# A three-norm decoder block in float32: probabilities and the folded matrix M split in place in PSUM, first norm on another engine

**Profiler page.** How to read it: one execution, slowest core, us unless ns; L and a number is a source line. 1 busy time by engine, 2 the same in 40 slices (tenths; PEclk the granted TensorE clock), 3 DMA queues, 4 the chain that set the end, 5 groups by cost and what they waited for, 6 DMA issues and landing times.

```text
span 2830.5 us, 53621 instructions
## 1 busy us (share of the span) xinstructions
PE 2480.9 (88%) x16002; PEld 2200.2 (78%) x16002; DVE 2368.7 (84%) x4828; ACT 1598.4 (56%) x5058; POOL 1435.1 (51%) x1120
## 2 busy tenths in 40 slices
PE   3898989989898998989989898998988989889895
PEld 3787778788787887778877787887878877878785
DVE  6779888898888978889798888878889788887975
ACT  2384663747557475563746647475574745638463
POOL 5264453645546364464645536355464644636441
PEclk8899999999999999999999999999999999999997
DMA  5011121112212021121211212022120211211100
GB/s 188 17 57 49 53 97 46 68 38 76 75 46 82 29 84 61 53 83 49 70 47 53 97 46 76 30 76 75 46 87 34 76 60 53 90 46 62 52 31 30
DMA packets 51348, 175.99 MB, mean 62 GB/s; under 512 B 5024, under 2 KB 5152, under 8 KB 46752
## 3 DMA queue, kind: packets, MB, share of 16 engines
q1 hardware_dynamic: 51104, 172.70, 17.4%
HBM read 139.13 MB, written 33.55 MB: 61 GB/s over the span
## 4 chain that ended last, share of the span: by engine, by line
PE 30%; DVE 23%; issue 20%; POOL 17%; ACT 8%; DMA 1%; POOLq 1%; DVEq 0%; ACTq 0%; SPq 0%
PE bank L344 7%; PE bank L346 7%; PE bank L345 7%; POOL e_buf L998 5%; POOL c_part L956 4%; DVE xa L1246 2%; POOL yr L1019 2%; PE bank L488 2%; DVE t_part L1196 2%; DVE xd_part L1146 2%; PE bank L446 2%; DVE xd_part L1152 2%; PE bank L397 2%; POOL xn_part L982 2%; ACT e_buf L682 2%
## 5 line engine op out<-in xcount | busy, mean ns | idle before, releaser
L760 ACT ACTIVATE e_buf<-bank,qmin 128x64 f32<-128x64 f32 x1024 | 311.7, 333 | 165.5 <-DVE e_buf L1323 165.5
L344 PE MATMUL bank<-ct_part,t_part 128*128 128x256 f32 x1024 | 316.3, 309 | 84.9 <-DVE t_part L1196 84.9
L344 PE MATMUL bank<-m_part,t_part 128*128 128x256 f32 x1024 | 313.3, 306 | 48.8 <-DVE t_part L1370 48.1
L998 POOL TENSOR_TENSOR e_buf<-e_buf,qrden 128x512 f32<-128x512 f32 x256 | 269.7, 1057 | 103.7 <-DVE qrden L1338 97.7
L346 PE MATMUL bank<-ct_part,t_part 128*128 128x256 f32 x1024 | 297.7, 291 | 0.0
L345 PE MATMUL bank<-ct_part,t_part 128*128 128x256 f32 x1024 | 297.0, 290 | 0.0
L346 PE MATMUL bank<-m_part,t_part 128*128 128x256 f32 x1024 | 289.0, 282 | 0.0
L345 PE MATMUL bank<-m_part,t_part 128*128 128x256 f32 x1024 | 288.7, 282 | 0.0
L693 ACT ACTIVATE t_part<-bank 128x512 fp32r<-128x512 f32 x256 | 149.9, 599 | 238.6 <-PE bank L346 224.7
L344 PEld LDWEIGHTS bank<-ct_part,t_part 128*128 128x128 f32 x1024 | 202.6, 198 | 95.3 <-DVE t_part L1196 72.5
L943 POOL TENSOR_TENSOR xt_part<-raw,xt_part 128x512 fp32r<-128x512 f32 x128 | 169.3, 1327 | 190.7 <-DVE xd_part L1152 129.6
(11 more groups left out here) (165 smaller groups left out, 8594.4 us busy)
## 6 DMA issues: line engine op xcount, KB each, us to landing
raw<-in_xt SPq DMA_DIRECT2D x64, 512.0 KB, 3.5
raw<-in_ctx SPq DMA_DIRECT2D x64, 512.0 KB, 4.6
xa<-in_x SPq DMA_DIRECT2D x64, 512.0 KB, 3.7
raw<-in_ctxt SPq DMA_DIRECT2D x64, 512.0 KB, 3.3
out<-x SPq DMA_DIRECT2D x32, 1024.0 KB, 3.8
vb<-in_bv_v SPq DMA_DIRECT2D x1, 1024.0 KB, 7.9
x<-in_bt SPq DMA_DIRECT2D x1, 1024.0 KB, 8.7
x<-in_art SPq DMA_DIRECT2D x1, 544.0 KB, 7.8
```

The lines of the kernel that those rows point to most:

```text
L344: mm(dst, stat(HI), mov(HI), start=first, stop=False)
L760: one = activation(e_buf[:, o + h * LD:o + (h + 1) * LD], bank("q", s)[:, h * LD:(h + 1) * LD], ACT.Exp, bias=qmin[:, s % 2, h:h + 1], sca ...
L998: tt(v, v, qrden[:, n % 2, :].unsqueeze(2).to_broadcast([P, LH, LD]), ALU.mult).then_inc(q_norm, 1)
```

**Old kernel.**

| what | value |
|---|---|
| time, median of 3 runs (range) | 2829.09 us (2826.98 to 2831.16) |
| span of the profiled execution | 2830.5 us |
| TensorE matmul busy | 2480.9 us, 88% |
| VectorE busy | 2368.7 us, 84% |
| ScalarE busy | 1598.4 us, 56% |
| GpSimd busy | 1435.1 us, 51% |
| chain that ended last | TensorE 30%, VectorE 23%, issue 20%, GpSimd 17%, ScalarE 8% |

**Task.**

```python
x = layernorm(x + attn(x))          # 4 heads of 512: sigmoid(4 * scale * q k^T), causal; q, k, v are x times sign vectors
x = layernorm(x + xattn(x, ctx))    # linear attention over 256 "channels": softmaxed keys and queries, 8 heads of 64
x = layernorm(x + ffn(x))           # 4 experts of rank 16, top 2

def attn(x):                        # per head
    return where(causal, sigmoid(4 * scale * Q @ K.T), 0) @ V
def xattn(q, ctx):                  # per head
    context = softmax(Wk ctx, -1) @ (Wv ctx).T
    out = Wo @ (context.T @ softmax(Wq q, -2) * scale) + bo
    return out / norm(out) * g * 16
```

**Change tried.** Three places are changed. The sum of M and bias stays in its PSUM bank, and the bank is freed by the low part instead of by the sum. The tanh is written in place in bank 4, `probs` scales and masks it there, the high part moves from VectorE to ScalarE, and the bank is freed by the low part instead of by the tanh; `av` waits for that release. The first norm moves from VectorE to ScalarE as eight `Identity` activations. The places of these steps in the engines' lists move too.

```diff
             def tanh(i, h):
                 act.wait_ge(*full(i, "qk", h))
-                if not (isinstance(i, int) and i == 0 and h == 0):
-                    act.wait_ge(prob_ready, i * H + h)
                 src = bank("qk", h)
-                activation(prob[:, 0:2, :].rearrange("p a t -> p (a t)"), src[:, 0:T], ACT.Tanh,
-                           scale=2.0 * HD ** -0.5)
-                activation(prob[:, 2, :], src[:, T + P:2 * T], ACT.Tanh,
-                           scale=2.0 * HD ** -0.5).then_inc(bank_free[bank_of("qk", h)], 1)
+                activation(src[:, 0:T], src[:, 0:T], ACT.Tanh, scale=2.0 * HD ** -0.5)
+                activation(src[:, T:T + P], src[:, T + P:2 * T], ACT.Tanh,
+                           scale=2.0 * HD ** -0.5).then_inc(tanh_done, 1)
+
+            def prob_hi_part(i, h):
+                act.wait_ge(prob_made, i * H + h + 1)
+                if h > 0:
+                    act.wait_ge(*full(i, "av", h - 1, 1))
+                activation(prob_part[:, HI, :, :].rearrange("p a t -> p (a t)"), bank("qk", h)[:, 0:T + P],
+                           ACT.Copy).then_inc(prob_hi, 1)
...
+            def x1_norm(i, c):
+                if c == 0:
+                    act.wait_ge(ln_nmr[0], i + 1)
+                cols = slice(c * 512, (c + 1) * 512)
+                for t in range(CT_):
+                    activation(xa[:, t, cols], xa[:, t, cols], ACT.Identity, bias=nmr[:, 0, t:t + 1],
+                               scale=rstd[:, 0, t:t + 1]).then_inc(ln_done[0], 1)
...
                 g_scale(i, 1)
                 tanh(i, 3)
                 xv_split_hi(i, 3)
+                prob_hi_part(i, 3)
                 gt_copy(i, 1)
...
                 exp_keys(i, 3, [1, 2, 3])
+                x1_norm(i, 0)
                 et_hi_parts(i, 3, 0)
                 x1_split_hi(i, 0)
                 g_scale(i, 2)
+                x1_norm(i, 1)
                 et_hi_parts(i, 3, 1)
                 et_hi_parts(i, 3, 2)
+                x1_split_hi(i, 1)
                 gt_copy(i, 2)
                 q_exps(i, 0)
                 et_hi_parts(i, 3, 3)
-                x1_split_hi(i, 1)
+                x1_norm(i, 2)
...
             def probs(i, h):
-                dve.wait_ge(*freed(i, "qk", h))
-                v.scalar_tensor_tensor(prob[:], prob[:], 1.0, halfmask[:], ALU.add,
-                                       ALU.mult).then_inc(prob_step, 1)
-                dve.wait_ge(prob_step, i * 2 * H + 2 * h + 1)
-                if h > 0:
-                    dve.wait_ge(*full(i, "av", h - 1, 1))
-                v.tensor_copy(prob_part[:, HI, :, :], prob[:]).then_inc(prob_step, 1)
-                dve.wait_ge(prob_step, i * 2 * H + 2 * h + 2)
-                v.tensor_tensor(prob_part[:, LO, :, :], prob[:], prob_part[:, HI, :, :].bitcast(F32),
-                                ALU.subtract).then_inc(prob_ready, 1)
+                dve.wait_ge(tanh_done, i * H + h + 1)
+                p3 = bank("qk", h)[:, 0:T + P].rearrange("p (a t) -> p a t", a=3)
+                v.scalar_tensor_tensor(p3, p3, 1.0, halfmask[:], ALU.add, ALU.mult).then_inc(prob_made, 1)
+
+            def prob_lo_part(i, h):
+                dve.wait_ge(prob_hi, i * H + h + 1)
+                v.tensor_tensor(prob_part[:, LO, :, :].rearrange("p a t -> p (a t)"), bank("qk", h)[:, 0:T + P],
+                                prob_part[:, HI, :, :].rearrange("p a t -> p (a t)").bitcast(F32),
+                                ALU.subtract).then_inc(bank_free[bank_of("qk", h)], 1)
...
             def m_add(i, h):
                 dve.wait_ge(*full(i, "mt", h, 2))
-                v.tensor_tensor(msum, bank("mt", h, 2)[:, 0:T], bo8[:],
-                                ALU.add).then_inc(bank_free[bank_of("mt", h)], 1)
+                m = bank("mt", h, 2)[:, 0:T]
+                v.tensor_tensor(m, m, bo8[:], ALU.add).then_inc(m_made, 1)
             def m_lo_part(i, h):
                 dve.wait_ge(m_hi, i * OT_ + h + 1)
-                v.tensor_tensor(m_part[:, h, LO, :], msum, m_part[:, h, HI, :].bitcast(F32),
-                                ALU.subtract).then_inc(m_lo, 1)
+                v.tensor_tensor(m_part[:, h, LO, :], bank("mt", h, 2)[:, 0:T], m_part[:, h, HI, :].bitcast(F32),
+                                ALU.subtract).then_inc(bank_free[bank_of("mt", h)], 1)
...
+                probs(i, 1)
                 et_lo_parts(i, 0, 2)
+                prob_lo_part(i, 1)
                 et_lo_parts(i, 0, 3)
-                probs(i, 1)
...
                 probs(i, 2)
                 et_lo_parts(i, 1, 2)
+                prob_lo_part(i, 2)
                 et_lo_parts(i, 1, 3)
...
                 probs(i, 3)
                 for c in range(CH):
                     key_min(i, 2, c)
+                    if c == 0:
+                        prob_lo_part(i, 3)
...
+                m_lo_part(i, 1)
                 if ffn:
                     ffn_add(i, 7)
-                m_lo_part(i, 1)
...
                 ln_finish(i, 0)
-                for c in range(CH):
-                    for t in range(CT_):
-                        ln_apply(xa, 0, t, slice(c * 512, (c + 1) * 512))
-                    if c == 0:
-                        et_lo_parts(i, 2, 3)
-                    elif c == 2:
-                        et_lo_parts(i, 3, 0)
+                et_lo_parts(i, 2, 3)
                 key_sum(i, 3)
+                et_lo_parts(i, 3, 0)
```

More of the change, by code:

```diff
@@ L140, in build @@
         xn_part = sb("xn_part", [P, 2, CT_, HD], F32R)
-        prob = sb("prob", [P, 3, P])
         prob_part = sb("prob_part", [P, 2, 3, P], F32R)
@@ L154, in build @@
         md = sb("md", [P, CT_, ARW])
-        msum = ybuf[:, 3, :]
         gated = ybuf[:, 1, :].rearrange("p (t a e) -> p t a e", t=CT_, a=2)
@@ L211, in build @@
         xn_hi, xn_lo = sem("xn_hi"), sem("xn_lo")
-        prob_step, prob_ready = sem("prob_step"), sem("prob_ready")
+        tanh_done, prob_made, prob_hi = sem("tanh_done"), sem("prob_made"), sem("prob_hi")
         xt_dhi = sem("xt_dhi")
@@ L218, in build @@
         et_hi, g_chunk = sem("et_hi"), sem("g_chunk")
-        m_hi, m_lo = sem("m_hi"), sem("m_lo")
+        m_made, m_hi = sem("m_made"), sem("m_hi")
         ln_stats = [sem(f"ln_stats{k}") for k in range(3)]
@@ L369, in av @@
             def av(i, h):
-                pe.wait_ge(prob_ready, i * H + h + 1)
+                pe.wait_ge(*freed(i, "qk", h))
                 pe.wait_ge(xn_lo, (i * H + h) * 2 + 2)
@@ L523, in linear @@
                         if n == 0:
-                            pe.wait_ge(m_lo, i * OT_ + OT_ - 1)
+                            pe.wait_ge(*freed(i, "mt", OT_ - 2, 2))
                         pair, a = divmod(n, 2)
@@ L529, in linear @@
                             if n == 0 and j == OT_ - 1:
-                                pe.wait_ge(m_lo, (i + 1) * OT_)
+                                pe.wait_ge(*freed(i, "mt", OT_ - 1, 2))
                             last = three(bank("y", pair)[:, a * T:(a + 1) * T],
@@ L708, in m_hi_part @@
             def m_hi_part(i, h):
-                act.wait_ge(*freed(i, "mt", h, 2))
-                activation(m_part[:, h, HI, :], msum, ACT.Copy).then_inc(m_hi, 1)
+                act.wait_ge(m_made, i * OT_ + h + 1)
+                activation(m_part[:, h, HI, :], bank("mt", h, 2)[:, 0:T], ACT.Copy).then_inc(m_hi, 1)
             def xv_split_hi(i, h):
@@ L806, in linear @@
                     xt_split_hi(nxt, 1)
+                    prob_hi_part(nxt, 0)
             def heads(i, ffn):
@@ L838, in heads @@
                 et_hi_parts(i, 0, 2)
+                prob_hi_part(i, 1)
                 et_hi_parts(i, 0, 3)
@@ L853, in heads @@
                 et_hi_parts(i, 1, 2)
+                prob_hi_part(i, 2)
                 et_hi_parts(i, 1, 3)
@@ L881, in heads @@
                 gt_copy(i, 3)
+                x1_split_hi(i, 2)
                 q_exps(i, 2)
-                x1_split_hi(i, 2)
+                x1_norm(i, 3)
             def first():
@@ L891, in first @@
                 xt_split_hi(0, 1)
+                prob_hi_part(0, 0)
             def rest(i):
@@ L1393, in linear @@
                                                ALU.add).then_inc(bank_free[bank_of("yt", q)], 1)
+                    if q == NT_ // 2 - 1 and a == 0 and nxt is not None:
+                        prob_lo_part(nxt, 0)
                     if nxt is not None and s in ahead:
@@ L1447, in heads @@
                     ffn_stats(i, 0)
+                m_lo_part(i, 0)
                 key_min(i, 1, 3)
@@ L1451, in heads @@
                     ffn_add(i, 3)
-                m_lo_part(i, 0)
                 residual(i, 1)
@@ L1479, in heads @@
                             ffn_stats(i, 3 + c)
+                m_lo_part(i, 1)
                 if ffn:
                     ffn_add(i, 7)
-                m_lo_part(i, 1)
-                if ffn:
                     ffn_stats(i, 6)
@@ L1531, in first @@
                 probs(0, 0)
```

(1 more changed line is left out.)

**Estimate beforehand.** VectorE was taken as the limit where the first norm is applied, TensorE as busy throughout earlier. Per turn 3.5 - 2.2 - 0.3 = 1.0 us lost, 16 us over sixteen: 2845 us, range 2795 to 2880.

**Effect.** The kernel now needs 2.0% more time.

The changed kernel takes 2890.69 us (2887.67 to 2892.95, four runs), against 2828.03 us before. It is slower by 62.7 us, beyond the upper end of the forecast range. The recorded ratio is 1.0198, with a 95% interval of 1.0171 to 1.0225; the two medians alone give 1.0222, within that interval.

The account below looks back on a forecast made before the run.

Parts of the forecast that it names:

- The two waits: Before the norm's stage, bank 4 held longer delays TensorE at group 1's fold (1.8 us) and last delta product (1.7 us).
- The norm's stage: Where the first norm is applied: moving eight norms from VectorE to ScalarE was to win 2.2 us a turn.
- 1.6 us of the wait: In the norm's stage, the part returning on ScalarE, where two norms precede the high part feeding the awaited low part.
- Shorter VectorE work: VectorE's steps on the probabilities, outside the two waits and the norm's stage, become shorter: 0.3 us a turn won.
- The strongest way to the other side: Before the norm's stage, VectorE's lag absorbs both bank waits; time near 2790 us; chance of faster 0.38.

**Why the prediction was wrong in size, and right in sign.**

**Main cause.** The change holds PSUM bank 4 until the low part is taken, and at two places a turn TensorE needs that bank next: the fold of group 1 waits 1.92 us, the last delta product 1.48 us. With only these two holds given up, of eight (four heads' probabilities, four groups' M), and all else of the change kept, the kernel took 2814.0 us, a ratio of 0.9934 to before instead of 1.0198. Where no product wants the bank soon, no cost of holding it is seen: three heads and three groups keep their holds in that kernel, and neither wait is left there.

**The two waits** were forecast at 1.8 and 1.7 us, 3.5 us a turn. They measured 1.92 and 1.48 us, and the turn was 4.85 us later behind them than ahead of them (from 1.18 us early to 3.67 us late). Of the other 1.45 us, 0.84 arose between the fold and the last delta product, where in every second turn TensorE ran at half clock, which the sum had no term for. This reading was right, and came from following one bank from user to user: who writes it next, who reads it last, and where each stands in its own engine's list.

**The norm's stage** is the step that failed. The prediction took TensorE's idle time in a 10 us window there, 3.85 us, as what moving the norm off VectorE can win, let "1.6 us of the wait" come back because two of the moved norms stand on ScalarE ahead of a high part, and counted 2.2 us a turn won. In the whole change the stage lost: the turn entered it 3.69 us late and left it, behind the first query product, 4.43 us late. The first of its two waits vanished (1.58 us won), but the second grew from 2.52 to 3.51 us, and the clock fell behind it. I had counted the two norms in ScalarE's list, and not that in VectorE's new list the low part stands behind a sum (`key_sum` of group 3), and that this sum waits for a scaling which is behind those norms and a split on ScalarE. VectorE stood 4.44 us at that sum, and the low part began 1.8 us after its input was ready. With only the norm and its neighbours in the lists moved, and no hold of bank 4, the wait grew to 3.5 us as well, and the stage won nothing (0.80 us early into it, 0.76 out of it). With the whole change, and the sum and the low part swapped, the kernel took 2852.3 us, 38 us less, and the stage won 1.4 us a turn: still not 2.2, because TensorE then waits 2.42 us for the scaling itself. The diff shows the new order; the sum's second wait is one line of its function, which I didn't follow.

**A term without a place in the sum: the clock.** Behind the 3.51 us wait the granted clock fell to half, from 2.4 to 1.2 GHz, and in one turn the next group of products took 2.61 us instead of 1.52. Windows of the kernel after, in that turn (busy us of each engine, then granted clock, DMA share, GB/s):

```profile
1360.00:1365.00 5.00, 2.93 (x26) 2.69 (x24) 0.62 (x1) 5.00 (x12) 1.28 (x2) 1.00 0.50 210
1365.00:1370.00 5.00, 3.56 (x19) 3.59 (x20) 1.76 (x5) 2.25 (x5) 4.14 (x2) 0.69 0.00 0
```

The second window has a granted clock of 0.69, which mixes 1.2 and 2.4 GHz: its products are 0.21 us apart, against 0.12 us in the group before. The window of before read for the prediction had as much idle time in all (3.85 us), in two pieces of 1.33 and 2.52 us, and 1.00. But that was one of the eight turns of which this holds: with the same two waits, the clock fell in this stage in 6 of the 14 turns before, and these are its six longest, 172.3 to 174.2 us where the others take 170.2 to 171.2. In the kernel after it fell in all 14. On average over the turns that group of products is 0.9 us slower than before in the kernel after, and 0.2 us with the swap alone, where the wait is 2.42 us. So most of this, too, goes with the place of the sum.

**Shorter VectorE work** on the probabilities was put at 0.3 us a turn; TensorE was 1.18 us early when head 2's value product began, and 1.56 us with only the probabilities changed. The sign was right, but the size is not shown: with only the norm moved, which leaves that work as it was, TensorE was 0.80 us early there too.

**The strongest way to the other side**, that VectorE lags TensorE anyway and so absorbs the waits, did not happen: between the second wait and the norm's stage the lateness stays at 3.67 to 3.69 us through 14 us of products. In one turn VectorE was busy for 10.8 of these 14 us, 77%, so it had room, and its minima and low parts there wait for what TensorE and ScalarE make.

Together: 1.0 us a turn was forecast, 3.9 us came. The difference of 2.9 us is the norm's stage (2.2 won were forecast, 0.7 lost were measured). That the rest comes out as forecast is luck: 1.35 us more than forecast between the waits are made up by 0.9 us more won ahead of them and 0.5 us won back while the queries run.

**What to carry to other kernels.**

Keeping a value in PSUM until its last reader saves a copy, and lengthens the life of the bank: for each bank ask which product of TensorE writes it next and when, and copy out early only where that is soon. When a step moves to another engine, read every wait of each step ahead of it in the new lists, in the functions and not only in the diff, because an engine that stops at one wait also holds back work whose input is ready. Read a clock term from many turns: one turn can be one of those without it. A part that loses can hide parts that win: with the two holds and one swap undone the kernel takes 2787.6 us, 1.6% less than before. The norm alone gave 0.9956; whether the six holds that were kept win anything beside it, no run tells (0.9934 with both, and the intervals overlap).

**What the runs showed of the hardware.**

- The clock did not answer to a wait's length alone. In two neighbouring turns of the kernel after, the same wait of 1.92 us stands before the fold; behind it the granted clock is 0.71 (a mix of 1.2 and 2.4 GHz) in one and 1.00 in the other, and such turns alternate, with 176.9 and 174.7 us. In the norm's stage the clock fell in all 14 turns where the wait was 3.5 us (the kernel after, and two others), in 6 of 14 before, where it was 2.52 us, and in 9 of 14 with the swap alone, where it was 2.42 us. Windows of 5 us that hold the fold, in the first and in the second turn:

```profile
1160.00:1165.00 5.00, 4.25 (x16) 3.62 (x17) 1.96 (x4) 0.42 (x2) 2.24 (x2) 0.71 0.00 0
...
1335.00:1340.00 5.00, 3.08 (x18) 2.30 (x17) 2.09 (x4) 1.94 (x4) 3.09 (x3) 1.00 0.00 0
```

- VectorE's steps on the probabilities became shorter when one of their two inputs moved from SBUF to PSUM: the low part's mean fell from 817 to 552 ns, the mask's from 711 to 557 ns. The shortest of them in SBUF were 557 and 546 ns, so the mean carried waiting, and in PSUM there is next to none. The page "SBUF — State Buffer" of the Trainium skill (section "SBUF: two separate sides") says that VectorE and GpSimd share one SBUF port pair, held by one instruction at a time. The trace agrees. M's low part, too, fell on average, from 717 to 416 ns. Before, 48 of its 64 steps took 0.42 to 0.43 us, beside no GpSimd instruction; the other 16 took 1.59 to 1.62 us, with GpSimd busy from start to end. After, only one of the 64 ran beside GpSimd at all, so M's steps tell who the other party was, and not what PSUM does. The probabilities' low parts tell that: after, 16 of their 64 steps ran beside GpSimd from start to end, and none took more than 0.56 us. The norm's mean of 1122 ns on VectorE was such a mixture as well: 82 steps of 0.53 to 0.55 us, and 46 of 1.68 to 2.61 us, all 46 beside GpSimd for most of their time.
